# A message-passing kernel: eight supers gathered from the raw features, spills between the split's rounds, four spilled supers in 20 steps

## The edit

The first eight supers are gathered from x itself and no longer from tabA, with a small index load of their own ahead of the others. In the loop, the eight steps that take these supers transpose the rows on TensorE, copy them to SBUF on ScalarE, and multiply them by the first third of W_msg inside hmm; VectorE then copies where it otherwise adds. For that the loop is written twice: two rounds with raw steps, 18 without. The loop's round is now 20 steps with four spilled supers (80 in all) where it was 16 steps with two (50 in all). The first 13 spills are issued between the rounds of the attribute split; each slot has its own spill semaphore, on which GpSimd waits itself. The row-wise dst loads, their subtraction and their store are moved forward, and use another buffer.

```diff
-PER = 16
-SPILLED = (1, 9)
+PER = 20
+SPILLED = (1, 6, 11, 16)
+RAW = 8
+EARLY = ((0, 1), (2, 3), (4,), (5, 6), (7,), (8, 9), (10,), (11, 12))
...
+            def spill_super(s):
+                sp.wait_ge(gathered[s % 2], (s // 2 + 1) * (16 * TS))
+                sp.dma_start(spill[s:s + 1, :, :].rearrange("o p n -> (o p) n"), G[:, s % RS, :])\
+                    .then_inc(spilled[s % RS], 16)
...
             for k in range(XP):
                 b = k % 2
+                for s in EARLY[k]:
+                    spill_super(s)
                 for q in range(3 * k, 3 * k + 3):
                     store_b(q)
...
-            for s in range(NE):
-                b = s % 2
-                sp.wait_ge(gathered[b], (s // 2 + 1) * (16 * TS))
-                sp.dma_start(spill[s:s + 1, :, :].rearrange("o p n -> (o p) n"), G[:, s % RS, :])\
-                    .then_inc(spilled[b], 16)
-                if s:
-                    sp.wait_ge(spilled[1 - b], ((s - 1) // 2 + 1) * 16)
-                    sp.sem_inc(slot_free, 1)
-            sp.wait_ge(spilled[1], 16 * NE // 2)
-            sp.sem_inc(slot_free, 1)
+            for s in range(EARLY[-1][-1] + 1, NE):
+                spill_super(s)
+            for b in range(RS):
+                sp.wait_ge(spilled[b], 16 * (NE // RS))
...
+            pool.wait_ge(idx0_in, 16)
+            for s in range(RAW):
+                if s >= 2:
+                    pool.wait_ge(gathered[s % 2], 16 * TS * (s // 2))
+                gather(s, x)
             pool.wait_ge(idx_in, 16)
             for k in range(4):
                 pool.wait_ge(a_out[k], 16 * (QT + (k == 0)))
             pool.wait_ge(sink_out, 16)
-            for s in range(NS):
-                if s == 2:
-                    pool.wait_ge(loc_out, 16 * NDR)
-                if s >= 2:
-                    pool.wait_ge(gathered[s % 2], 16 * TS * (s // 2))
-                if s >= RS:
-                    pool.wait_ge(slot_free, s - RS + 1)
-                gather(s)
+            for s in range(RAW, NS):
+                pool.wait_ge(gathered[s % 2], 16 * TS * (s // 2))
+                if RS <= s < NE + RS:
+                    pool.wait_ge(spilled[s % RS], 16 * ((s - RS) // RS + 1))
+                if s >= NE + RS:
+                    pool.wait_ge(slot_free, s - NE - RS + 1)
+                gather(s, tabA)
...
+            act.dma_start(idx_all[:, 0:RAW * TS], srcT[:, 0:RAW * TS]).then_inc(idx0_in, 16)
...
+            def xt_tiles():
+                for t in range(TS):
+                    last = pe.matmul(ps[0:C, t // 4, (t % 4) * P:(t % 4 + 1) * P], Gs[:, t * C:(t + 1) * C], ident[:, :],
+                                     start=True, stop=True)
+                last.then_inc(xt_pe, 1)
...
                     pe.matmul(o, rE[:, b, t * P:(t + 1) * P], w3p[:, :], start=True, stop=False)
+                    if raw:
+                        pe.matmul(o, XT[:, t * P:(t + 1) * P], w12[0:C, 0:C], start=False, stop=False)
                     last = pe.matmul(o, OHT[:, b, t * P:(t + 1) * P], Bw[:, b, :], start=False, stop=True)
...
+                if q == 14:
+                    dve.wait_ge(dstr_in, 16 * NDR)
```

More of the change, by code:

```diff
@@ L57, in gnn_kernel @@
     NE = len(SPILLED) * NIT
+    RIT = RAW // len(SPILLED)
     HX = C1 + W
@@ L157, in gnn_kernel @@
         dst_t = rO[:, :, :].rearrange("p b n -> p (b n)")[:, 0:NT + TS].bitcast(I32)
-        Gf = G[:, :, :].rearrange("p r n -> p (r n)")[:, 2 * TS * C:]
-        dst_r = [Gf[:, k * 3 * SE // 2:k * 3 * SE // 2 + SE].bitcast(I32) for k in range(NDR)]
-        loc_r = [Gf[:, k * 3 * SE // 2 + SE:(k + 1) * 3 * SE // 2].bitcast(BF16) for k in range(NDR)]
+        dst_r = [X2w[:, k * 3 * SE // 2:k * 3 * SE // 2 + SE].bitcast(I32) for k in range(NDR)]
+        loc_r = [X2w[:, k * 3 * SE // 2 + SE:(k + 1) * 3 * SE // 2].bitcast(BF16) for k in range(NDR)]
         assert NS < 512
+        XT = rO[0:C, 3, :]
         Rst = [rO[0:C, b, :] for b in range(4)]
@@ L169, in gnn_kernel @@
         dst_in = sem("dst_in")
+        dstr_in = sem("dstr_in")
         idx_in = sem("idx_in")
+        idx0_in = sem("idx0_in")
         we_in = sem("we_in")
@@ L178, in gnn_kernel @@
         b_out = [sem(f"b_out{b}") for b in range(3)]
-        spilled = [sem(f"spilled{b}") for b in range(2)]
+        spilled = [sem(f"spilled{b}") for b in range(RS)]
         gs_in = sem("gs_in")
@@ L244, in gnn_kernel @@
         scat_done = sem("scat_done")
+        xt_pe = sem("xt_pe")
+        xt_copied = sem("xt_copied")
         sadd_done = sem("sadd_done")
@@ L298, in super_at @@
             i, u = i + u // PER, u % PER
-            return len(SPILLED) * i + SPILLED.index(u) if spilled_step(u) else NE + 3 + (PER - 2) * i + ring_step(u)
+            if spilled_step(u):
+                return len(SPILLED) * i + SPILLED.index(u)
+            return NE + 3 + (PER - len(SPILLED)) * i + ring_step(u)
         def ring_step(u):
-            return u - (u > SPILLED[0]) - (u > SPILLED[1])
+            return u - sum(u > v for v in SPILLED)
         def turn_at(i, u):
@@ L329, in _, with store_loc, load_part @@
             sp.dma_start(be[:, 0, :], b_edge[None, :]).then_inc(wedge_in, 16)
-            sp.dma_start(dst_t, dstT).then_inc(dst_in, 16)
             for k in range(NDR):
                 n = min(P, NS + 1 - k * P)
-                sp.dma_start(dst_r[k][0:n, :], dst_rows[k * P:k * P + n, :]).then_inc(dst_in, 16)
+                sp.dma_start(dst_r[k][0:n, :], dst_rows[k * P:k * P + n, :]).then_inc(dstr_in, 16)
+            sp.dma_start(dst_t, dstT).then_inc(dst_in, 16)
             def table_rows(tab, q):
                 return tab[q * NQ:(q + 1) * NQ, :].rearrange("(p h) c -> p (h c)", h=4)
+            def store_loc():
+                sp.wait_ge(loc_done, NDR)
+                for k in range(NDR):
+                    n = min(P, NS + 1 - k * P)
+                    sp.dma_start(dloc_rows[k * P:k * P + n, :], loc_r[k][0:n, :]).then_inc(loc_out, 16)
+            def load_part(k):
+                sp.dma_start(part[k % 2], ea_flat[:, k * XC:(k + 1) * XC]).then_inc(part_in[k % 2], 16)
+            def spill_super(s):
+                sp.wait_ge(gathered[s % 2], (s // 2 + 1) * (16 * TS))
+                sp.dma_start(spill[s:s + 1, :, :].rearrange("o p n -> (o p) n"), G[:, s % RS, :])\
+                    .then_inc(spilled[s % RS], 16)
             for q in range(QB):
@@ L341, in _ @@
                 sp.dma_start(table_rows(tabA, q), abS[:, q % 4, :]).then_inc(a_out[q % 4], 16)
-            for b in range(2):
-                sp.dma_start(part[b], ea_flat[:, b * XC:(b + 1) * XC]).then_inc(part_in[b], 16)
+                if q == 16:
+                    store_loc()
+            sp.wait_ge(loc_out, 16 * NDR)
+            for k in range(2):
+                load_part(k)
             sp.wait_ge(we_split, 6)
@@ L350, in _ @@
                 .then_inc(wsc_out, 16)
[L352 to L355, removed]
             sp.wait_ge(zeros_set, 1)
@@ L375, in _ @@
                 if k + 2 < XP:
-                    sp.dma_start(part[b], ea_flat[:, (k + 2) * XC:(k + 3) * XC]).then_inc(part_in[b], 16)
+                    load_part(k + 2)
             for q in range(3 * XP, QB):
@@ L488, in _, with gather @@
                                pattern=[[-1, P]], channel_multiplier=1).then_inc(consts, 1)
-            def gather(s):
+            def gather(s, table):
                 for t in range(TS):
-                    pool.indirect_dma_start(G[:, s % RS, t * C:(t + 1) * C], None, tabA,
+                    pool.indirect_dma_start(G[:, s % RS, t * C:(t + 1) * C], None, table,
                                             bass.IndirectOffsetOnAxis(ap=idx_all[:, s * TS + t:s * TS + t + 1], axis=0))\
                         .then_inc(gathered[s % 2], 16)
+            pool.wait_ge(idx0_in, 16)
[3 more added lines that the diff above has]
+                gather(s, x)
             pool.wait_ge(idx_in, 16)
@@ L554, in _ @@
             act.dma_start(room[C:C1, 0:NP], xT[C:C1, :]).then_inc(x1_in, 16)
-            act.dma_start(idx_all[:, :], srcT).then_inc(idx_in, 16)
+            act.dma_start(idx_all[:, RAW * TS:], srcT[:, RAW * TS:]).then_inc(idx_in, 16)
             for dst, src in ((w12[0:C, C:2 * C], W_msg[C:2 * C, :]), (w12[C:C1, C:2 * C], b_msg[None, :]),
@@ L628, in _ @@
             relh(2, 0)
[L629 to L635, removed]
+            for lo, hi, raw in ((0, RIT, True), (RIT, NIT, False)):
+                with act.Fori(lo, hi) as i:
+                    for u in range(PER):
+                        n, b = PER * i + 3 + u, (u + 1) % 2
+                        act.wait_ge(hmm_done, n)
+                        if raw and spilled_step(u):
+                            act.wait_ge(xt_pe, super_at(i, u) + 1)
+                            act.activation(XT, ps[0:C, 0:2, :].rearrange("c b n -> c (b n)"), ACT.Copy)\
+                                .then_inc(xt_copied, 1)
+                        relz(n + 1, 1 - b)
```

(55 more changed lines are left out.)

## The computation

```python
# x: 12500 x 96; src, dst: 412500 edges, sorted by dst; edge_attr: 412500 x 4
def mlp(h, W, b, gamma, beta):            # statistics over all rows
    h = relu(h @ W + b)
    mu, var = h.mean(0), square(h - h.mean(0)).mean(0)
    return gamma * (h - mu) * rsqrt(var + 1e-5) + beta

node_feat = mlp(x, W_node, b_node, ...)
edge_feat = mlp(edge_attr, W_edge, b_edge, ...)
message = concat([x[src], x[dst], edge_feat], axis=1)      # 412500 x 288
message = mlp(message, W_msg, b_msg, ...)
agg = segment_sum(message, dst, 12500)
out = layernorm(x + agg + node_feat)
```

## Where the time went without the edit

| | before |
|---|---|
| median of three runs | 4376.73 us |
| the profiled execution's own time | 4370.87 us |
| its span in the profile | 4368.7 us |
| TensorE matmul busy | 3214.9 us (74%) |
| GpSimd busy | 3160.4 us (72%) |
| VectorE busy | 1485.8 us (34%) |
| ScalarE busy | 1229.6 us (28%) |
| mean busy share of 16 DMA engines, 2000 to 3000 us | 0.36 |
| chain that ended last, GpSimd gathers | 60% |
| chain that ended last, issue | 23% |

### Profiler output for the unedited kernel

The page is one execution under the profiler, slowest core; times in us unless marked ns, Lnnn a source line. Parts: engine busy times, 40 slices in busy tenths (PEclk is TensorE's granted clock), DMA queues, the critical chain, the costliest instruction groups (busy, mean ns, idle before and its releaser), DMA issues.

```text
span 4368.7 us, 60461 instructions
## 1 busy us (share of the span) xinstructions
PE 3214.9 (74%) x18596; PEld 2742.8 (63%) x18596; DVE 1485.8 (34%) x3303; ACT 1229.6 (28%) x1868; POOL 3160.4 (72%) x3284
## 2 busy tenths in 40 slices
PE   6688888966677776766667777776777667767776
PEld 5442222966676666766666767666766666666766
DVE  3679998422222222222222222222222222222224
ACT  1348986312112121211121212111212121211114
POOL 2777775777777777777777777777777777777775
PEclk9999999988777878688787777777777787778775
DMA  6755553433333333333333333333333333333331
GB/s 190 260 144 140 142 142 85 118 84 83 80 83 84 79 83 80 83 83 79 86 80 83 79 84 83 83 79 83 80 83 82 80 82 81 82 81 82 84 79 58
DMA packets 272677, 416.50 MB, mean 95 GB/s; under 512 B 123090, under 2 KB 132620, under 8 KB 268324
## 3 DMA queue, kind: packets, MB, share of 16 engines
q0 software_dynamic: 103168, 158.67, 19.2%
q1 hardware_dynamic: 163645, 225.42, 17.3%
q10 hardware_dynamic: 5788, 31.64, 2.8%
HBM read 367.92 MB, written 47.51 MB: 95 GB/s over the span
## 4 chain that ended last, share of the span: by engine, by line
POOL 60%; issue 23%; DVE 5%; DMA 4%; ACT 4%; PE 3%; SPq 1%; POOLq 0%; ACTq 0%; DVEq 0%
POOL G L494 60%; ACT rO L600 3%; DVE rO L987 3%; DMA room<-pieces 2%; DMA tabB<-HXb 1%; PE ps L739 1%; PE ps L706 1%; SPq L328 1%; PE ps L759 0%; DVE X L936 0%; PE ps L848 0%; PE ps L780 0%; DMA X<-in_x 0%; DMA tabA<-Hpre 0%; PE ps L789 0%
## 5 line engine op out<-in xcount | busy, mean ns | idle before, releaser
L494 POOL DMA_INDIRECT G<-tabA,idx_all x3224 | 3125.4, 969 | 1159.8 <-issue 1041.0
L789 PE MATMUL ps<-HXb 128*97 128x137 f32 x6448 | 1313.0, 382 | 977.1 <-DVE gacc L1025 971.1
L789 PEld LDWEIGHTS ps<-HXb 128*97 128x97 f32 x6448 | 1203.9, 240 | 1023.3 <-DVE gacc L1025 949.2
L1016 DVE TENSOR_TENSOR Hpre<-ps,G 128x768 f32<-128x768 f32 x353 | 338.1, 958 | 2488.0 <-DMA G<-tabA,idx_all 2196.5
L780 PEld LDWEIGHTS ps<-w3p,rO 97*128 97x128 f32 x6448 | 1097.5, 206 | 85.2 <-issue 42.2
L615 ACT ACTIVATE HXb<-Hpre 128x768 f32<-128x768 f32 x403 | 342.1, 849 | 2696.9 <-issue 2223.8
L780 PE MATMUL ps<-w3p,rO 97*128 97x96 f32 x6448 | 1082.8, 303 | 0.0
L781 PE MATMUL ps<-Bw,rO 120*128 120x96 bf16 x3224 | 687.0, 213 | 0.0
L987 DVE SCALAR_TENSOR_TENSOR rO<-ps,rO 96x1024 f32<-96x1024 f32 x403 | 462.0, 1216 | 2.1 <-ACT rO L600 1.5
L759 PE MATMUL ps<-room,weS 39*96 39x512 bf16 x806 | 403.1, 639 | 72.4 <-DMA room<-pieces 61.3
L608 ACT ACTIVATE rO<-ps 96x1024 f32<-96x1024 f32 x404 | 405.2, 1003 | 136.1 <-PE ps L770 136.1
(11 more groups left out here) (121 smaller groups left out, 820.7 us busy)
## 6 DMA issues: line engine op xcount, KB each, us to landing
dlB<-dloc_rows SPq DMA_DIRECT2D x404, 240.0 KB
G<-tabA,idx_all POOLq DMA_INDIRECT x3224
room<-pieces ACTq DMA_DIRECT2D x101, 288.0 KB
eaS<-pieces SPq DMA_DIRECT2D x404, 72.0 KB
spill<-G SPq DMA_DIRECT2D x50, 384.0 KB, 3.3
Gs<-spill SPq DMA_DIRECT2D x50, 384.0 KB, 3.1
pieces<-X SPq DMA_DIRECT2D x24, 404.0 KB, 3.2
Bw<-tabB SPq DMA_DIRECT2D x403, 22.5 KB
```

The source lines that it names most:

```text
L494: pool.indirect_dma_start(G[:, s % RS, t * C:(t + 1) * C], None, tabA, bass.IndirectOffsetOnAxis(ap=idx_all[:, s * TS + t:s * TS + t + 1], ...
L789: last = pe.matmul(ps[0:C1, 6 + b, 0:HX], HXb[:, b, t, 0:C1], HXb[:, b, t, :], start=(t == 0), stop=(t == TS - 1))
L1016: dve.tensor_tensor(Hpre[:, b, :].rearrange("p (k n) -> p k n", k=2), ps[:, 2 + 2 * b:4 + 2 * b, 0:4 * C], src.rearrange("p (k n) -> p k n ...
```

## Measured

Run time went down by 2.4%.

The changed kernel takes 4273.59 us (median of four runs, 4271.11 to 4278.79) where the kernel before takes 4377.62 us (four runs, one more than the table before has): a ratio of 0.9764, 95% interval 0.9747 to 0.9781. It is faster by 104.0 us. The profiled execution after took 4274.95 us, with a span of 4273.1 us; the one before took 4370.87 us, so the two profiles stand 95.9 us apart. The other 8.1 us are in how far each profiled execution lies from its median (6.8 us under it before, 1.4 us over it after), and nothing in the profiles accounts for them.

A forecast was written before the change was run, and what follows sets the result against it. The prediction took the issue of 3,224 gathers on GpSimd to bound the kernel. From 4376.7 us it took 115 us of removed waits (76 + 39) and added back 8, for about 4269 us, range 4250 to 4292.

The forecast's parts named there:

- The wait for the table: GpSimd's start: the 79.2 us wait until the first table is stored shrinks to a few us, removing 76 us.
- The slot waits: GpSimd before the loop runs: waits of 15.7 us for the first spill and 23.6 us for a ring slot go, removing 39 us.
- 8 us back: Added to the time: gathers beside the x load land later, and the table may be late; 8 us together.
- the pace: GpSimd's row of gathers: 1.2925 us per gather, 10.34 per super, kept although spills leave less DMA room.
- The loop was to start when super 80 lands: Loop start: moves from 753 us to near 850 us, at no cost while the loop keeps up.
- 8.3 us a step: Loop: 20 steps hold 16 ring supers, so gathers supply 8.3 us a step, against 9.0 before.
- the way to a slower kernel: Loop: stays at 9.0 us a step from 850 us, giving about 4568 us; chance of slower 0.06.

## Afterwards

### Why the prediction was right, and where a step was off

A super is 1,024 edges, which GpSimd fetches with eight gathers into one of the ten slots of a ring, G. A spilled super is copied from its slot to DRAM, so that the slot is free again without the loop; all others keep theirs until the loop has read them. A raw super is gathered from x and not from the table that must be stored first. The split is the stage ahead of the loop that cuts the edge attributes into bf16 pieces; early spills are those issued between its rounds.

The kernel is set by the row of 3,224 gathers on GpSimd, and the gain is the time by which that row moved forward. In the traces the last gather starts at 4190.3 us after the change and at 4286.0 us before it, and the final stage behind it takes 82.8 and 82.7 us. That is the main cause: 77.8 us from the earlier first gather and 39.6 us from slot waits that vanished, 117.4 us in all, of which slower gathers and new waits took back 21.7 us.

- The forecast of 4269 us (its sum, 4376.7 - 115 + 8, makes 4269.7) is 4.6 us under the measured 4273.59 us.
- The wait for the table was expected to shrink by 76 us. The first gather moved by 77.8 us. Without the raw supers alone the wait of 80.0 us came back, the last gather stood 72.1 us later, and the kernel took 4343.4 us, 69.8 us more.
- The slot waits were expected to go with 39 us. They did: 0.3 us is left. Two parts are needed for it. With the spills put back behind the split, the kernel took 4354.5 us, with a wait of 99.3 us for the first slot; with 50 spilled supers in place of 80, it took 4393.1 us, with a wait of 123.7 us for the loop to free one.
- The sum added 8 us back for gathers that land later beside the load of x and for a table that may be late; no row gave their size. The first came as 5.2 us of waits for two gathered supers, in a stretch (0 to 50 us) in which the DMA engines were 0.94 busy. The second did not come: the ninth super, the first from the table, followed at the usual gap of 0.3 us.
- The step that was off is the pace. The sum kept it at the 1.2925 us per gather of the kernel before, on the ground that "the gathers' pace hangs on GpSimd", and so put its change at nothing. Without its waits the row took (4187.2 - 5.5) / 3223 = 1.2975 us per gather, which is 16 us more: 10.2 us of issue time and 6.0 us of busy time. Thus the sum had 107 us of gain and the traces show 95.7. That the total came out near the forecast all the same is luck in part: the two medians lie 8.1 us further apart than the two profiled executions.
- The loop was to start when super 80 lands, near 850 us. Its first add came at 863.2 us, and what released it was TensorE's result, not gathered rows. The 80th spill went out at 848.2 us; the loads for the loop's first steps stand behind it in SyncE's queue, and VectorE waited 96.5 us until the dst rows of the first step had landed, at 856.1 us. The later start cost nothing. The loop kept up at 8.3 us a step, as worked out, VectorE still waited 1975.0 us for gathered rows, and GpSimd waited for no slot that the loop had to free. So the way to a slower kernel, a loop that stays at 9.0 us a step, did not come about.

The three parts are no sum of shares. Taken out one at a time, they cost 119.5 us (the 80 spilled supers), 81.0 us (the early spills) and 69.8 us (the raw supers), 270 us together for a gain of 104. Each guards one place at which the same row of gathers stops, and a stop that is removed ahead of another only lengthens the next. That raw supers and early spills without the room are worth nothing is measured; each part alone on the kernel before was not tried. Nor was a fourth part taken out, the move of the row-wise dst loads: in the kernel before they use G from its third slot on, and their last store goes out only at 87.0 us, so that without the move the gathers from x could not pass their second super until then.

What stays open is why the pace is slower. The issue time was 1041.0 us before and 1051.2 us after, and some 9 us of the difference lie in 28 long gaps, one at every 112th gather, which all the kernels here have: they add up to 69.0 us before and 78.4 us after. They take 70.7 us with 16 steps and raw supers, 76.9 us with 20 steps and no raw supers, but 70.3 us with late spills, whose loop and whose 2.40 MB of instruction transfers are those of the changed kernel. So the longer round is not shown to be the reason. The added busy time shows in the loop, where between 2000 and 3000 us a gather took 0.968 us for 0.961 before; what lengthens it there stays open too.

### What to carry to other kernels

Where one engine issues a long row of work, write down its first issue, its last, and every wait in between; the time is the start plus the count times the pace plus the waits. Moving the start gains only what the next stop allows, so count the buffers ahead of each stop: here, with the early start, ten slots and 50 spilled supers were full at 646 us, while the consumer started at 768 us, and only 30 more spilled supers let the early start reach the end. The consumer started 110 us later than before at no cost, as its steps, 8.3 us each, kept up with the supply.

### What the runs showed of the hardware

GpSimd's gathers take longer beside some VectorE instructions. The timeline of the changed kernel during the split, with some of VectorE's and GpSimd's lines:

```profile
124.10 1.84 DVE L975 TENSOR_TENSOR X<-X 128x1616 f32<-128x1616 f32 x1
...
124.54 2.21 POOL L511 DMA_INDIRECT G<-tabA,idx_all  x1 [0.30 <-issue]
...
127.06 1.23 POOL L511 DMA_INDIRECT G<-tabA,idx_all  x1 [0.30 <-issue]
...
127.16 1.00 DVE L978 CAST X<-X 128x1616 bf16<-128x1616 f32 x1
...
128.59 0.94 POOL L511 DMA_INDIRECT G<-tabA,idx_all  x1 [0.30 <-issue]
```

The gather that began inside the subtraction (124.10 to 125.94 us) took 2.21 us for the usual 0.94, and ended 0.8 us behind it. In all eight rounds of the split the gather beside this subtraction was longer, 1.51 to 2.22 us. The gather beside the cast that follows took 1.23 us and ended 0.1 us behind it.

The Trainium skill, "SBUF — State Buffer", section "Who interferes with whom", says that a VectorE instruction with two SBUF inputs contends with a GpSimd instruction that reads SBUF. The trace agrees: both inputs of this subtraction lie in SBUF, the gather reads its indices there, and in seven of the eight rounds it took the same 2.21 or 2.22 us. The cast has one input, and its smaller effect is told as measured.

At every 112th gather there is a longer gap in issue, 2.0 to 4.9 us, in each of the five kernels. In the changed kernel, the chain of work that ended last shows some of them (start, us, what):

```profile
462.00 3.00 issue
604.47 2.25 issue
746.25 2.10 issue
887.93 2.03 issue
```

The lines lie 142 us apart, 112 times the usual 1.25 us and little more. What makes the gap is open. It does not go with the packets of instructions: between 1000 and 4000 us the kernel before had 21 gaps and 21 such packets, but the gaps were 144.2 us apart on average and the packets 146.7 us, so that a packet came 59 us after its gap at the start of that stretch and 109 us after it at the end.

Transfers of instructions grew with the round of 20 steps. The page's queues (packets, MB, share), first of the kernel before, then of the changed one:

```profile
q14 instruction: 57, 0.47, 0.0%
q8 instruction: 19, 0.31, 0.0%
```

```profile
q8 instruction: 73, 1.20, 0.1%
q14 instruction: 146, 1.20, 0.1%
```

That is 2.40 MB for 0.78 MB before. With the raw supers' double loop at 16 steps it was 0.90 MB, and with one loop of 20 steps 2.13 MB, so it is the round of 20 steps with its four spilled supers that brings them, and not the second copy of the loop. The Trainium skill, "Runtime: NRT & Kernel Launch", section "Instruction fetch mechanics", says that code comes in blocks of 16 KiB and that a taken branch to code outside the loaded window makes a transfer first. The trace agrees in size for one queue, 1.20 MB in 73 packets being 16.4 KB each; the other queue's 146 packets are of 8.2 KB. That it is the loop's branch that makes these transfers, no run here shows.
